# Attention scores: float32 keys and queries as loaded, in place of three products of split parts

### What does this kernel compute?

```python
# 64 sequences, 32 new tokens, 32 query heads on 8 key heads of 128, 16 pages of 32 cached keys
q = rope(rmsnorm(x @ Wq.T), pos); k = rope(rmsnorm(x @ Wk.T), pos); v = x @ Wv.T
k_all = concat([k_cache[block_table], k]); v_all = concat([v_cache[block_table], v])   # 512 + 32 keys
scores = einsum('bqhd,bkhd->bhqk', q, k_all) / sqrt(128)
scores = where(valid, scores, -1e30)
o = einsum('bhqk,bkhd->bqhd', softmax(scores), v_all) @ Wo.T
```

### Which lines change?

The splits of keys and queries and their buffers go. A score is a float32 product of `qst` and `kst` as loaded, in two pieces of 9 and 8 pages (288 and 256 columns), which meet at the border of two PSUM banks. The next keys' load waits for the scores instead of the low halves. The 32 new keys' probabilities are normalised once for four heads by a product with broadcast reciprocals, with a semaphore of its own (`pn_ready`), and VectorE waits for the scores before the multiplication by the reciprocal instead of after it.

```diff
-    HW = W // 2
+    BANK = 512
+    CUT = NPB // 2 * PSIZE
+    FIRST = BANK + CUT - W
...
-        khi = sb("khi", [P, HK, W], F32R)
-        klo = sb("klo", [P, HK, W], F32R)
-        psS = [ps(f"psS{i}", [P, 2, 512]) for i in range(2)]
-        psN = psS[1][:, 0, HW:HW + ROWS]
+        psS = [ps(f"psS{i}", [P, 2 * BANK]) for i in range(2)]
+        psN = psS[1][:, BANK + CUT:BANK + CUT + ROWS]
...
-                    sp.wait_ge(klo_ready, used)
+                    sp.wait_ge(s_mm, used)
...
-                if not early:
-                    sp.wait_ge(qlo_ready, b * 2 - 2)
...
-            def low(g, l):
-
-                m, i, h = g * STEPS + l, l // NH % 2, l % NH
-                pool.wait_ge(khi_ready, m + 1)
-                nc.gpsimd.tensor_tensor(klo[:, h, :].rearrange("p (k n) -> p k n", n=PSIZE), kst[i][:, :, h, :],
-                                        khi[:, h, :].rearrange("p (k n) -> p k n", n=PSIZE).bitcast(F32), ALU.subtract)\
-                    .then_inc(klo_ready, 1)
-
-            for l in range(SPLIT):
-                low(0, l)
             values(0, 1, True)
...
-                    if l + SPLIT < STEPS or not last:
-                        low(g, l + SPLIT)
...
-                if l % G4 == 0:
-                    pe.wait_ge(qlo_ready, g * QUADS + l // G4 + 1)
-                pe.wait_ge(klo_ready, m + 1)
-                qs = slice(h * ROWS, (h + 1) * ROWS)
-                for k in range(2):
-                    ks = slice(k * HW, (k + 1) * HW)
-                    mm = split3(pe, psS[l % 2][:, k, 0:HW], (qhi[i][:, qs], qlo[i][:, qs]),
-                                (khi[:, h, ks], klo[:, h, ks]), True, True)
+                if h == 0:
+                    turn = g * (BT // 2) + l // NH // 2 + 1
+                    pe.wait_ge(q_in[i], 16 * turn)
+                    pe.wait_ge(k_in[i], 16 * NPB * turn)
+                for cols, some in ((slice(FIRST, BANK), slice(0, NPB - NPB // 2)),
+                                   (slice(BANK, BANK + CUT), slice(NPB - NPB // 2, NPB))):
+                    mm = pe.matmul(psS[l % 2][:, cols].rearrange("p (k n) -> p k n", n=PSIZE),
+                                   qst[i][:, h * ROWS:(h + 1) * ROWS], kst[i][:, some, h, :], start=True, stop=True)
                 mm.then_inc(s_mm, 1)
...
+                    pe.wait_ge(pn_ready, g * QUADS + l // G4 + 1)
...
-            def queries(g, j, k):
...
-            def high(g, l):
...
-                if not zero(m, NH):
-                    act.wait_ge(s_mm, m - NH + 1)
-                nc.scalar.activation(khi[:, h, :].rearrange("p (k n) -> p k n", n=PSIZE), kst[i][:, :, h, :], ACT.Copy)\
-                    .then_inc(khi_ready, 1)
...
-                    if l % NH in (1, 3) and (l // NH + 1 < BT or not last):
-                        queries(g, l // NH + 1, l % NH // 3)
-                    if l + SPLIT < STEPS or not last:
-                        high(g, l + SPLIT)
...
-            def queries(g, j, k):
...
-                nc.vector.tensor_tensor(qlo[i][:, half], qst[i][:, half], qhi[i][:, half].bitcast(F32), ALU.subtract)\
-                    .then_inc(qlo_ready, 1)
...
-                nc.vector.tensor_tensor_reduce(out=p_sb[:, h, :].rearrange("p (k n) -> p k n", k=2),
-                                               in0=psS[l % 2][:, :, 0:HW],
-                                               in1=mask[i][:].rearrange("p (k n) -> p k n", k=2), scale=-SCALE,
+                nc.vector.tensor_tensor_reduce(out=p_sb[:, h, :], in0=psS[l % 2][:, FIRST:FIRST + W],
+                                               in1=mask[i][:], scale=-SCALE,
                                                scalar=BIG, op0=ALU.add, op1=ALU.min,
                                                accum_out=negm[:, h:h + 1]).then_inc(s_ready, 1)
 
-            def norm(g, l):
+            def norm(g, l, scored):
 
                 m, h = g * STEPS + l, l % NH
                 dve.wait_ge(e_ready, m + 1)
                 nc.vector.reciprocal(rtot[:, h:h + 1], tot[:, h:h + 1]).then_inc(r_ready, 1)
+                if scored:
+                    scores_done(g, l + 2)
                 dve.wait_ge(r_ready, m + 1)
-                nc.vector.tensor_scalar(p_sb[:, h, 0:L], p_sb[:, h, 0:L], rtot[:, h:h + 1], None, ALU.mult)
-
-            def norm_new(g, l):
-
-                h = l % NH
-                nc.vector.tensor_scalar(pn_sb[:, h, :], p_sb[:, h, L:W], rtot[:, h:h + 1], None, ALU.mult)\
+                nc.vector.tensor_scalar(p_sb[:, h, 0:L], p_sb[:, h, 0:L], rtot[:, h:h + 1], None, ALU.mult)\
                     .then_inc(p_ready, 1)
+                if l % G4 == G4 - 1:
+                    four = slice(h - G4 + 1, h + 1)
+                    nc.vector.tensor_tensor(pn_sb[:, four, :], p_sb[:, four, L:W],
+                                            rtot[:, four].unsqueeze(2).to_broadcast([P, G4, S]), ALU.mult)\
+                        .then_inc(pn_ready, 1)
...
-                        norm(g, l + AHEAD - 2)
-                        if ahead:
-                            scores_done(g, l + AHEAD)
-                        norm_new(g, l + AHEAD - 2)
+                        norm(g, l + AHEAD - 2, ahead)
                     if ahead:
                         least(g, l + AHEAD)
...
-                        if l % NH in (1, 4):
-                            queries(g, l // NH + 1, l % NH // 4)
```

More of the change, by code:

```diff
@@ L903, in attention @@
         kst = [t["kst0"], sb("kst1", [P, NPB, HK, PSIZE])]
-        khi = sb("khi", [P, HK, W], F32R)
-        klo = sb("klo", [P, HK, W], F32R)
         vst = [t["vst0"], sb("vst1", [P, CH, HK * HD])]
         qst = [sb(f"qst{i}", [P, HK * ROWS]) for i in range(2)]
-        qhi = [sb(f"qhi{i}", [P, HK * ROWS], F32R) for i in range(2)]
-        qlo = [sb(f"qlo{i}", [P, HK * ROWS], F32R) for i in range(2)]
         vnew = sb("vnew", [P, HK // G4, G4, HD])
@@ L932, in attention @@
         rows_ready = sem("a_rows_ready")
[L933 to L936, removed]
         mask_ready = sem("a_mask_ready")
@@ L942, in attention @@
         p_ready = sem("a_p_ready")
+        pn_ready = sem("a_pn_ready")
         pT_mm = sem("a_pT_mm")
@@ L1145, in _ @@
         def _(act):
-            def queries(g, j, k):
[L1148 to L1153, removed]
-            def high(g, l):
-                m, i, h = g * STEPS + l, l // NH % 2, l % NH
-                if h == 0:
-                    act.wait_ge(k_in[i], 16 * NPB * (g * (BT // 2) + l // NH // 2 + 1))
-                if not zero(m, NH):
-                    act.wait_ge(s_mm, m - NH + 1)
-                nc.scalar.activation(khi[:, h, :].rearrange("p (k n) -> p k n", n=PSIZE), kst[i][:, :, h, :], ACT.Copy)\
-                    .then_inc(khi_ready, 1)
             def exps(g, l):
@@ L1183, in probs_out @@
                 nc.scalar.activation(pT[l % 4][:], psT[l % 2][:], ACT.Copy).then_inc(pT_ready, 1)
[L1185 to L1188, removed]
             for l in range(AHEAD - 1):
-                high(0, l + 2)
                 exps(0, l)
@@ L1193, in _ @@
                 probs_out(0, k)
-                high(0, AHEAD + 1 + k)
             def group(g, last):
@@ L1228, in _ @@
         def _(dve):
-            def queries(g, j, k):
-                b, i = g * BT + j, j % 2
-                dve.wait_ge(qhi_ready, b * 2 + k + 1)
-                half = slice(k * G4 * ROWS, (k + 1) * G4 * ROWS)
-                nc.vector.tensor_tensor(qlo[i][:, half], qst[i][:, half], qhi[i][:, half].bitcast(F32), ALU.subtract)\
-                    .then_inc(qlo_ready, 1)
             def cached_keys(g, j):
@@ L1287, in _ @@
             nc.vector.memset(mask[1][:, L:W], 0.0).then_inc(mask_ready, 1)
-            queries(0, 0, 0)
             cached_keys(0, 0)
-            queries(0, 0, 1)
             for l in range(AHEAD):
                 if l > 1:
-                    norm(0, l - 2)
-                    norm_new(0, l - 2)
-                scores_done(0, l)
+                    norm(0, l - 2, True)
+                else:
+                    scores_done(0, l)
                 least(0, l)
```

### What did one profiled run look like?

The page is one execution under the profiler, slowest core; times in us unless marked ns, Lnnn a source line. Parts: engine busy times, 40 slices in busy tenths (PEclk is TensorE's granted clock), DMA queues, the critical chain, the costliest instruction groups (busy, mean ns, idle before and its releaser), DMA issues. The chain is left out here.

```text
span 2776.6 us, 56685 instructions
## 1 busy us (share of the span) xinstructions
PE 2513.6 (91%) x16162; PEld 2177.5 (78%) x16162; DVE 1894.9 (68%) x4176; ACT 1593.2 (57%) x4495; POOL 1446.8 (52%) x1236
## 2 busy tenths in 40 slices
PE   6999999999988888888888888888888888999998
PEld 4555877877876888888888888888888886777776
DVE  6434555555512899999999999999999996232221
ACT  2224666666633777777777777777777775222221
POOL 6402777776721666666666666666666660101011
PEclk9999999999998999999999999999999999999999
DMA  3211333333343677777777777777777774323230
GB/s 114 80 57 57 96 97 107 94 94 110 94 148 116 237 250 253 258 253 253 241 245 252 250 258 259 242 240 249 253 259 252 257 272 173 112 78 111 78 110 22
DMA packets 366640, 484.72 MB, mean 175 GB/s; under 512 B 35552, under 2 KB 274400, under 8 KB 363888
## 3 DMA queue, kind: packets, MB, share of 16 engines
q1 hardware_dynamic: 310768, 315.59, 34.2%
q0 software_dynamic: 37376, 134.76, 14.2%
q10 hardware_dynamic: 18432, 33.56, 3.1%
HBM read 391.50 MB, written 92.27 MB: 174 GB/s over the span
## 5 line engine op out<-in xcount | busy, mean ns | idle before, releaser
L1049 POOL TENSOR_TENSOR klo<-kst,khi 128x544 fp32r<-128x544 f32 x512 | 688.3, 1345 | 377.8 <-ACT khi L1162 375.4
L1169 ACT ACTIVATE p_sb<-p_sb,negm 128x544 f32<-128x544 f32 x512 | 381.3, 745 | 336.7 <-DVE negm L1257 317.2
L1118 PE MATMUL psO<-pT,vst 128*128 128x128 f32 x4096 | 542.4, 276 | 0.0
L1118 PEld LDWEIGHTS psO<-pT,vst 128*128 128x128 f32 x4096 | 499.2, 192 | 0.0
L1103 PE MATMUL psTp<-ident,p_sb 128*128 128x128 f32 x2048 | 317.8, 278 | 165.4 <-DVE pn_sb L1274 165.4
L1269 DVE TENSOR_SCALAR p_sb<-p_sb,rtot 128x512 f32<-128x512 f32 x512 | 420.7, 822 | 18.2
L1103 PEld LDWEIGHTS psTp<-ident,p_sb 128*128 128x128 f32 x2048 | 233.0, 141 | 198.3 <-DVE pn_sb L1274 193.0
L1257 DVE CUSTOM_DVE_ANT_0 p_sb<-psS,mask 128x544 f32<-128x544 f32 x512 | 364.0, 711 | 0.9 <-PE psS L50 0.6
L48 PE MATMUL psS<-khi,qhi 128*128 128x272 f32 x1024 | 340.5, 333 | 16.2 <-POOL klo L1049 16.1
L1162 ACT ACTIVATE khi<-kst 128x544 fp32r<-128x544 f32 x512 | 330.6, 646 | 1.5 <-DMA kst<-kTn_dram 1.5
L48 PE MATMUL psP<-whi,xThi 128*128 128x512 f32 x768 | 315.7, 411 | 12.5 <-ACT stage L833 8.8
(11 more groups left out here) (186 smaller groups left out, 4827.8 us busy)
## 6 DMA issues: line engine op xcount, KB each, us to landing
kst<-kT_dram SPq DMA_DIRECT2D x1024, 128.0 KB
qT_dram<-stage SPq DMA_DIRECT2D x128, 256.0 KB, 2.3
qst<-qT_dram SPq DMA_DIRECT2D x64, 512.0 KB, 6.2
oT_dram<-oT ACTq DMA_DIRECT2D x128, 256.0 KB, 5.0
raw<-oT_dram SPq DMA_DIRECT2D x32, 1024.0 KB, 6.1
wraw<-wqkv_dram SPq DMA_DIRECT2D x12, 1024.0 KB, 5.0
kTn_dram<-stage SPq DMA_DIRECT2D x32, 256.0 KB, 2.3
vn_dram<-stage SPq DMA_DIRECT2D x32, 256.0 KB, 2.0
```

The costliest lines, as they stand in the source:

```text
L1049: nc.gpsimd.tensor_tensor(klo[:, h, :].rearrange("p (k n) -> p k n", n=PSIZE), kst[i][:, :, h, :], khi[:, h, :].rearrange("p (k n) -> p k ...
L1118: mm = pe.matmul(out[:, l % G4, :], vst[i][:, c, h * HD:(h + 1) * HD], pT[l % 4][:, c * P:(c + 1) * P], start=(l % G4 == 0 and c == 0), st ...
L1169: nc.scalar.activation(p_sb[:, h, :], p_sb[:, h, :], ACT.Exp, bias=negm[:, h:h + 1], scale=-1.0, accum_out=tot[:, h:h + 1]).then_inc(e_rea ...
```

### What were the times without the change?

| What | Before |
|---|---|
| Time, median of 3 runs | 2778.72 us |
| Span of the profiled execution | 2776.6 us |
| Busy over the span: PE, DVE, ACT, POOL | 2513.6, 1894.9, 1593.2, 1446.8 us |
| Busy from 1100 to 1500 us (inside attention): PE, DVE, ACT, POOL | 352.33, 381.98, 294.30, 271.14 us |
| Granted TensorE clock, DMA in that stretch | 1.00, 248 GB/s |
| Head-steps from 1100 to 2200 us | 400 |

### Faster or slower?

Faster: a run takes 4.1% less time than it did.

The kernel after takes 2663.02 us (median of 4 runs, 2661.84 to 2673.87), the kernel before 2778.03 us beside it (4 runs, 2777.12 to 2780.63). The ratio is 0.959, 95% interval 0.9572 to 0.9608: 115 us less. The profiled executions span 2660.3 and 2776.6 us.

What follows compares the result with a forecast made beforehand. VectorE set the pace; TensorE would become the limit. Four heads at 9.7 plus 0.1 to 0.6 us instead of 11.0 save 0.7 to 1.2 us, 128 times: 90 to 150 us, less some waits, giving 2,675 us (2,630 to 2,730).

Steps and rivals of the forecast that it cites:

- VectorE's normalisation takes 824 ns but 0.49 us undisturbed: Attention stage: VectorE's normalisation averages 824 ns, 0.49 us without GpSimd's low halves; the change saves 0.33 us per head-step.
- Three of four small normalisations saved: VectorE, attention stage: the change removes three of four small normalisations, helping VectorE fall from 2.6 to under 2.2 us.
- A score costs 0.86 to 0.94 us instead of 0.84: TensorE's score product: 544 float32 columns passed twice take 0.86 to 0.94 us, at worst 1.0; six products took 0.84.
- the way to slower that the prediction named: TensorE streams keys in runs of 32 at half rate: score 1.9 us, kernel about 3,150 us; chance of slower 0.07.
- Four heads at 9.8 to 10.3 us instead of 11.0: Attention stage, TensorE limiting: 9.7 plus 0.1 to 0.6 us per four heads, saving 0.7 to 1.2 us, 128 times.
- VectorE under 2.2 us in a head-step, and ScalarE too: Attention stage: VectorE falls from 2.6 us a head-step, ScalarE from 2.0, to under 2.2 us; neither limits any more.
- gathers of values issued beside the load of new values: GpSimd issues gathers in a bunch beside the new values' load; some unsized saving taken off for such remaining waits.

### Why was the prediction right?

The prediction said that VectorE set the pace, that it was held up by GpSimd's work on the low halves, that without the splits TensorE would become the limit with a longer score product, and that 90 to 150 us would be saved less some waits: 2,675 us, between 2,630 and 2,730. Measured: 2663.02 us, ratio 0.959 (0.9572 to 0.9608).

**The main cause** is that GpSimd's subtraction of the keys' low halves, 1.34 us in every head-step of 2.75 us, no longer holds up VectorE, so that TensorE no longer waits for normalised probabilities (132 us of waits in 1,100 us before, none after). Over the whole stage TensorE's idle time fell from 171 to 15 us, while the longer score product raised its busy time by 43 us; the stage became 113 us shorter. With that subtraction alone left out of the kernel before, and all other splits and small normalisations kept, the kernel took 2645.05 us instead of 2778.53, 133 us less. With a subtraction of the same shape on tiles that nothing else uses put back into the kernel after, VectorE's normalisation of 128 x 512 rose from 521 to 966 ns and the kernel from 2663.02 to 2693.74 us. In the kernel before, three normalisations in a row that meet a subtraction, each at another moment, all end 0.28 us after it:

```profile
1603.08 1.63 DVE L1269 TENSOR_SCALAR p_sb<-p_sb,rtot 128x512 f32<-128x512 f32 x1
1603.09 1.34 POOL L1049 TENSOR_TENSOR klo<-kst,khi 128x544 fp32r<-128x544 f32 x1 [2.18 <-ACT khi L1162]
...
1604.85 1.35 POOL L1049 TENSOR_TENSOR klo<-kst,khi 128x544 fp32r<-128x544 f32 x1 [0.42 <-ACT khi L1162]
...
1605.61 0.87 DVE L1269 TENSOR_SCALAR p_sb<-p_sb,rtot 128x512 f32<-128x512 f32 x1
...
1606.99 1.36 POOL L1049 TENSOR_TENSOR klo<-kst,khi 128x544 fp32r<-128x544 f32 x1 [0.80 <-ACT khi L1162]
...
1607.97 0.66 DVE L1269 TENSOR_SCALAR p_sb<-p_sb,rtot 128x512 f32<-128x512 f32 x1
```

Between 1100 and 1500 us, 91 normalisations of the kernel before overlap a subtraction. 73 of them end 0.27 to 0.30 us after it, whenever they started. The other 18 started some 0.4 us before it and took 0.48 to 0.49 us, as long as without it. So a held normalisation is not slowed in proportion: it waits for the subtraction to end.

- *VectorE's normalisation takes 824 ns but 0.49 us undisturbed.* Right: its mean was 521 ns after and 487 ns in the kernel before without the subtraction; the small one of 128 x 32 fell from 556 to 244 ns when only the scores were changed. The Trainium skill, "SBUF — State Buffer", section "SBUF: two separate sides", describes a pair of ports that VectorE, for some of its instructions, and GpSimd share by an exclusive lock: whichever starts first has it for the whole instruction, and the other waits. The trace agrees: 73 normalisations that start with or after a subtraction end just after it, and the 18 that clearly start first are not lengthened; one that starts with the 1.34 us subtraction lasts 1.63 us in the kernel before, and 1.60 us where the subtraction was put back.
- *Three of four small normalisations saved.* Worth nothing that can be measured in the end: with the score part alone the kernel took 2667.55 us, and its interval of ratios (0.9587 to 0.9619) overlaps that of the whole change. Put alone into the kernel before, the new normalisation was worth 52 us (2726.41 us), since there VectorE still set TensorE's pace; how much of that came from the fewer instructions and how much from the wait that was moved with them was not separated. The gains of the two parts do not add.
- *A score costs 0.86 to 0.94 us instead of 0.84.* Right: 0.92 us from start to start. 0.08 us times 512 are about 41 us that the float32 product costs, and TensorE's busy time in the stage rose by 43; runs of 32 keys, 256 elements apart, cost TensorE nothing that shows; the way to slower that the prediction named, such keys streaming at half rate (about 3,150 us), did not come. The Trainium skill, "FP8 and Floating Point Precision", section "TensorE Precision Notes", gives a true float32 product four passes. This trace has 544 columns in 0.92 us, 1.69 ns a column, and six float32r products of 272 columns in 0.84 us, 0.51 ns a column with the start of the group in it, 3.3 times less: not far from four, but the trace does not count passes.
- *Four heads at 9.8 to 10.3 us instead of 11.0.* Right: 900 us for 358 head-steps are 10.06 us. That is 0.94 us saved, times 128, 120 us. The attention stage became 1415.4 - 1302.8 = 112.6 us shorter: some 8 us of the steady gain are lost outside the steady stretch, where TensorE waits for loads of queries and new values (3.35 and 1.67 us at two places near the end), and 4 us come back because the stage starts earlier. The prediction took off something for gathers of values issued beside the load of new values: TensorE waited 9.0 us in the stage for the new values, and for the gathered ones the trace names no wait.
- *VectorE under 2.2 us in a head-step, and ScalarE too.* Right, with room: 237.08 and 240.21 us busy in 400, 1.5 us each of 2.51, while TensorE is busy for 398.95.

The prediction counted the longer score product as a price, but did not ask what the kernel would gain without paying it. Of the two ways to be rid of the subtraction, leaving it out and keeping the three products took 18 us less than the change did, though TensorE was idle there for 65 us of the stage against 15. That run multiplies every sequence's keys with the low halves of the first, so it is a measure and not a version. Whether a split whose subtraction ran on another engine would keep any of this was not tried.

### What carries over to other kernels?

A VectorE instruction whose mean is well above its shortest case is probably being held up, and the profile counts the hold as busy time: compare the longest and shortest of one form with what GpSimd does at the same moment before believing that VectorE is full. What the hold costs depends on the engine behind it: a subtraction of the same shape cost 133 us where VectorE set the pace and 31 us where TensorE did. Do not add the gains of two edits that relieve the same engine; here one of them was worth 52 us alone and nothing that could be measured beside the other.

### What did the runs show of the hardware that was not expected?

- An engine need not be full for holds on it to cost time: in the kernel after with the subtraction put back, VectorE was busy for 312.28 of 400 us, TensorE for 390.94, and the kernel still lost 31 us.
- Only some instructions of VectorE are held. With the subtraction put back, the normalisation went from 521 to 966 ns and the building of the mask from 477 to 1087 ns, both from SBUF to SBUF; the adding of the mask with the minimum out of PSUM stayed at 715 and 714 ns, the reciprocal at 155 and 153 ns, the copy out of PSUM at 686 and 681 ns.
- GpSimd's issue of a gather holds VectorE as well, by less: in the kernel after, which has no subtraction, a normalisation that runs into the end of a gather's issue takes 0.56 to 0.70 us instead of 0.49 and ends some 0.25 us after it.
- When VectorE no longer limits, transfers begin to show: DMA moved 274 GB/s after against 248 before (1100 to 1500 us), and in the kernel before without the subtraction ScalarE waited 141 us in 900 for keys.
